# Second ternary MLP: the second row chunk quantized one tile later, and the output bias added tile by tile

**Profiler page.** The page is one execution under the profiler, slowest core; times in us unless marked ns, Lnnn a source line. Parts: engine busy times, 40 slices in busy tenths (PEclk is TensorE's granted clock), DMA queues, the critical chain, the costliest instruction groups (busy, mean ns, idle before and its releaser), DMA issues. The chain is left out here.

```text
span 907.7 us, 16965 instructions; the slowest of 8 cores (898.1 to 907.7 us)
## 1 busy us (share of the span) xinstructions
PE 685.2 (75%) x5329; PEld 349.6 (39%) x5329; DVE 665.9 (73%) x1376; ACT 539.0 (59%) x685; POOL 258.1 (28%) x246
## 2 busy tenths in 40 slices
PE   0235773356589999999874887899999998465886
PEld 0113332224455333333352476643333335244574
DVE  3578948789866999999326468599999952887632
ACT  4887872148544698777853624347777786254422
POOL 1123226456624004000002833400630000354443
PEclk9997696558889999999996997999999999678897
DMA  8995100030042101000004003310100000311000
GB/s 240 330 306 191 41 1 1 1 135 17 1 144 74 37 5 34 2 2 1 2 1 150 1 1 132 96 37 2 37 2 2 2 2 1 105 47 42 0 2 12
DMA packets 18613, 50.78 MB, mean 56 GB/s; under 512 B 3920, under 2 KB 10973, under 8 KB 15966
## 3 DMA queue, kind: packets, MB, share of 16 engines
q1 hardware_dynamic: 18520, 49.70, 17.5%
q10 hardware_dynamic: 8, 0.00, 0.0%
HBM read 45.16 MB, written 4.47 MB: 55 GB/s over the span
## 5 line engine op out<-in xcount | busy, mean ns | idle before, releaser
L2919 ACT ACTIVATE arena<-ps 128x1024 f32<-128x1024 f32 x256 | 247.9, 1022 | 74.2 <-PE ps L2773 73.4
L2867 DVE TENSOR_REDUCE arena<-ps 128x1 f32<-128x512 f32 x448 | 275.9, 683 | 9.4 <-PE ps L2743 7.1
L2789 PE MATMUL ps<-arena 128*32 128x256 f32 x2048 | 158.6, 390 | 3.4 <-issue 1.2
L2743 PE MATMUL ps<-arena 48*128 48x512 bf16 x480 | 150.4, 380 | 1.2 <-DVE arena L2864 0.8
L2773 PE MATMUL ps<-arena 49*128 49x512 bf16 x512 | 114.9, 381 | 4.8 <-ACT arena L2919 4.7
L2743 PEld LDWEIGHTS ps<-arena 48*128 48x128 bf16 x480 | 40.7, 93 | 122.8 <-issue 118.5
L2072 POOL TENSOR_TENSOR arena<-arena,neghalf 128x4 f32<-128x4 f32 (+1 forms) x12 | 16.9, 1407 | 239.3 <-DVE arena L2038 131.0
L163 ACT ACT_TABLE_LOAD x15 | 19.2, 1283 | 99.6 <-PEq L3005 22.8
L2206 PE MATMUL ps<-arena,w 128*128 128x512 bf16 (+1 forms) x244 | 63.5, 427 | 14.8 <-DVE arena L2198 12.7
L2789 PEld LDWEIGHTS ps<-arena 128*32 128x32 f32 x2048 | 43.4, 108 | 69.2 <-issue 63.8
L1455 PE MATMUL ps<-ident,arena 128*128 128x128 f32 x108 | 20.2, 346 | 49.2 <-DVE arena L1350 18.3
(11 more groups left out here) (392 smaller groups left out, 1235.5 us busy)
## 6 DMA issues: line engine op xcount, KB each, us to landing
arena<-in_ada_w SPq DMA_DIRECT2D x6, 1536.0 KB, 22.0
arena<-in_w SPq DMA_DIRECT2D x9, 1024.0 KB, 11.7
arena<-qk SPq DMA_DIRECT2D x72, 64.0 KB, 2.2
qk<-arena SPq DMA_DIRECT2D x16, 256.0 KB, 2.2
arena<-in_cond_w SPq DMA_DIRECT2D x1, 3584.0 KB, 14.7
arena<-in_w SPq DMA_DIRECT2D x3, 768.0 KB, 8.9
arena<-in_ada_w SPq DMA_DIRECT2D x1, 1792.0 KB, 10.7
arena<-in_w SPq DMA_DIRECT2D x7, 256.0 KB, 18.1
```

The source lines that it names most:

```text
L2743: return nc.tensor.matmul(m.ps[:, bank:bank + BANK], q_st[rows, s, j // 2, q * P:(q + 1) * P], k_st[rows, s, j // 2, half * BANK:(half + 1 ...
L2789: mm = nc.tensor.matmul(m.ps[32 * j:32 * j + 32, PV_BANK + cols.start:PV_BANK + cols.stop], v_st[:, h // 2 % 2, t, j, :], prob[:, step % S ...
L2867: nc.vector.tensor_reduce(maxes[:, h % 2, col, half:half + 1], m.ps[:, bank:bank + BANK], AX.X, ALU.max).then_inc(maxed.sem, 1)
L2919: nc.scalar.activation(prob[:, step % SLOTS, 2 * r:2 * r + 2, :].rearrange("p j n -> p (j n)"), m.ps[:, (2 + 2 * r) * BANK:(4 + 2 * r) * B ...
```

**Timings so far.**

| | before |
|---|---|
| median of 3 runs | 909.44 us (906.59 to 909.74) |
| profiled execution | 909.97 us, span 907.7 us |
| VectorE busy over the span | 665.9 us (73%) |
| TensorE busy over the span | 685.2 us (75%) |
| Pool busy over the span | 258.1 us (28%) |
| second ternary MLP | from about 786 to 831 us |
| VectorE busy, 788 to 793 us | 3.73 of 5.00 us |
| VectorE busy, 793 to 800 us | 5.27 of 7.00 us, TensorE's granted clock 0.50 |
| VectorE busy, 800 to 826 us | 20.97 of 26.00 us, granted clock 0.93 |
| Pool busy, 793 to 800 us | 4.66 of 7.00 us |

**Computes.**

```python
def act_quant(x):
    s = 127.0 / jnp.clip(jnp.max(jnp.abs(x), axis=-1, keepdims=True), EPS)
    return jnp.clip(jnp.round(x * s), -128, 127) / s
def bitlinear(x, w, b):
    return act_quant(x) @ weight_quant(w).T + b
def adaln(x, c, g, w, b):
    scale, shift = jnp.split(bitlinear(c[:, None, :], w, b), 2, axis=-1)
    return rmsnorm(x, g) * (1 + scale) + shift
...
xn = adaln(x, c, g2, w_ada2, b_ada2)                           # x: 1024 rows of 256
h = jax.nn.gelu(bitlinear(xn, w_fc1, b_fc1), approximate=False)  # 1024 wide
x = x + bitlinear(h, w_fc2, b_fc2)
```

**Modification.** In the stage without a gate, VectorE finds the row maxima of the second chunk and quantizes it after `hidden_row(1)` and not after `hidden_row(0)`. Pool no longer adds the output bias in two operations of four tiles, one before and one after `shift_rows(1)`; it adds it in eight operations of one tile, two at the head of each of the first four turns of its loop, ahead of the rounding of hidden tiles 0 and 1 in the third and fourth turn. The semaphore `biased` now counts tiles.

```diff
             def add_row(i):
-                dve.wait_ge(*biased.upto(i // CT + 1))
+                dve.wait_ge(*biased.upto(i + 1))
...
-                if i == 0:
+                if i == (0 if gated else 1):
                     largest_rows(1)
-                if i == (1 if gated else 0):
+                if i == 1:
                     row_quantize(1)
...
             def add_rows(i):
                 x, rows, b = m.X[:, i, :], att[:, i % 4, :], i // TB
                 pool.wait_ge(*out_ready.upto(i + 1))
+                if not gated:
+                    pool.wait_ge(*biased.upto(i + 1))
                 pool.tensor_tensor(x, x, rows, ALU.add).then_inc(added.sem, 1)
...
-            def add_bias(c):
-                x = m.X[:, c * CT:(c + 1) * CT, :]
-                pool.tensor_tensor(x, x, over_tiles(bias_down), ALU.add).then_inc(biased.sem, 1)
-                pool.wait_ge(*biased.upto(c + 1))
+            def add_bias(i):
+                x = m.X[:, i, :]
+                pool.tensor_tensor(x, x, bias_down, ALU.add).then_inc(biased.sem, 1)
 
             rows_rstd(1)
             if gated:
                 norm_rows(1)
             else:
-                add_bias(0)
                 shift_rows(1)
-                add_bias(1)
             for i in range(T + LAG + 3):
...
+                if not gated and i < T // 2:
+                    add_bias(2 * i)
+                    add_bias(2 * i + 1)
                 if not gated and LAG <= i < T + LAG:
                     quantize_hidden(i - LAG)
...
-            biased=0 if gated else CH)
+            biased=0 if gated else T)
```

**Estimate beforehand.** The prediction took VectorE as the bound in the second ternary MLP. Savings of 1.9 and 1.4 us, less 0.7 and 0.4 given back, made 2.2 us less: 907.2 us, range 904.7 to 909.9.

**Outcome.** About level: a run takes 0.19% less time than it did.

| | before | after |
|---|---|---|
| median of 20 runs each | 907.84 us | 906.22 us |
| ratio after to before | | 0.9981, 95% interval 0.9973 to 0.9990 |
| profiled execution, span | 909.97, 907.7 us | 905.57, 903.2 us |
| first film product to last output add | 40.2 us on six cores, 41.2 and 41.3 on two | 38.2 to 38.3 us on all eight |

A forecast was written before the change was run, and what follows sets the result against it.

The forecast's parts named there:

- The film products no longer slowed by Pool's bias pass: Way into the second ternary MLP: four film products take 3.68 us beside Pool's first bias pass, 1.67 without; about 1.9 us saved.
- VectorE's wait for the shift filled by reading the second tile's product: Before Pool's shift ends: the second tile's product, ready at 792.1 but read at 799.42, fills VectorE's 1.41 us wait; 1.4 saved.
- The quantization slowed by the per-tile adds: Six of eight bias adds, some 0.73 us each, run beside scale steps and four quantizing operations; 0.7 us given back.
- The way to no gain that the prediction feared: Every quantizing operation waits out one add and late Pool quantization delays following tiles: 2.9 + 1.0 against 3.3 us, so 910.0.
- The last two adds ahead of Pool's rounding: Ahead of Pool's quantization of the second tile: they need 1.46 us against 0.98 idle; about 0.4 us comes back to VectorE.
- The sum: Over the whole stage: 2.2 us less, none taken up later, since the next stage starts when this one ends.

**Why the prediction was right, and which terms were off.**

The main cause of the 1.7 us is that VectorE no longer waits behind Pool's first bias pass. Its four film products (L1653, the second chunk's tiles times their rows' norm factors and the scale) took 3.68 us with the pass beside them and 1.67 us without, on all eight cores, and Pool's shift, which hangs on them, starts 2.01 us sooner. Everything else that the change does comes to nothing in sum: 1.19 gained, 0.84 and 0.35 lost. The stage meant below is the stretch from the first film product to the last output add, 40.2 us before and 38.2 after; the gain of the rest is small only in this sum, as neither half of the change keeps the 2.0 us alone.

- **The film products no longer slowed by Pool's bias pass, forecast 1.9 us, measured 2.01.** Right (its own rows, 3.68 less 1.67, give 2.0). The prediction said that the two engines share access to SBUF and left open how; the runs show that one waits for the other to finish. In the kernel before the first of the four took 2.49 us and the other three 0.47 each: it ended at 791.82, 0.28 us after Pool's pass (791.54). With both bias passes whole behind the shift, a VectorE operation of four elements per partition took 2.38 us, 0.23 with Pool quiet, and ended with Pool's second pass. The Trainium skill, "SBUF — State Buffer", section "Who interferes with whom", says that VectorE, in an instruction with two SBUF inputs or in one of its two-port modes, contends with GpSimd (Pool in the profile) for a shared pair of SBUF ports, that whoever comes first holds it for its whole instruction while the other blocks fully, and that reductions don't take part. The traces agree with this: the waits above end about where Pool's instruction does, and the row maxima, a reduction, took 1.22 us with Pool busy and with Pool quiet.
- **VectorE's wait for the shift filled by reading the second tile's product, forecast 1.4 us, measured 1.19.** The step was right in kind and too large. What is saved is the time of the operation that is moved (1.2 us), not the wait (1.41 us); the shorter of the two counts. With the new place of the quantization alone, the third tile was read 1.19 us sooner and 0.22 us of the wait were left.
- **The quantization slowed by the per-tile adds, forecast 0.7 us, measured 0.84.** From the second chunk's row maxima to what follows its quantization it took 4.65 us, against 3.81 before. With the bias left out it took 3.07 on six cores, so the adds cost 1.6 us in all. The kernel before already paid 0.7 us to its second pass: a 128x4 scale step took 0.90 us beside it and 0.17 with Pool quiet. (The prediction set 0.14 us against the 0.90; that is the time of a 128x1 operation.) The way to no gain that the prediction feared, each quantizing operation waiting out one add of 0.73 us (2.9 us in all), did not come true: those four took 1.88 us beside the adds and 1.14 without.
- **The last two adds ahead of Pool's rounding, forecast 0.4 us lost (its own rows, 1.46 less 0.98, give 0.5): this step missed.** In the kernel after Pool rounded the second hidden tile 0.72 us after VectorE's step, as before (0.71), and nothing was lost between the fifth tile and the end. About as much, 0.35 us, was lost elsewhere, between the third and the fourth tile, and that it was as much is luck: TensorE turns the second chunk and makes the fourth product only when the chunk is quantized, both still at half its clock (1.94 and 1.91 us on the slowest core, granted clock 0.50 from 796 to 802 us), and VectorE, 2.35 us ahead of the kernel before by then, had to wait for that product, 0.28 us. Since VectorE was late by that, Pool had time for its two adds. With Pool's half of the change alone, where VectorE reached the fourth tile without that wait, the two adds did cost the forecast 0.4 us (the gain fell from 1.2 to 0.8 at the sixth tile, on the four cores where TensorE's clock rose early). The two losses stand in the same place of the pipeline and don't add: Pool's roundings of the first and the second hidden tile start 3.13 us apart both in the kernel after and with Pool's half alone, 2.76 before.
- **The sum, forecast 2.2 us less, measured 2.0 in the stage and 1.7 (0.9 to 2.5) in the whole.** Nothing was taken up later, as forecast: the next stage's first film product starts 0.41 us after the last output add, before and after. The forecast time of 907.2 us was counted from a median of 909.44 us in three runs; over 20 runs the kernel before took 907.84 us, and so the kernel after came out at 906.22.

Neither half carries it alone. With Pool's half alone the stage took 39.4 us on the four cores where TensorE's clock rose early and 39.8 to 39.9 on the others, with VectorE's half alone 39.1 to 39.4, with both 38.2, from 40.2 (41.2 and 41.3 on two cores where the clock rose late). Their whole times, 1.0012 (0.9991 to 1.0034) and 0.9999 (0.9986 to 1.0012) of the kernel before, are too coarse to show their 0.8 to 1.1 us; what tells them apart are these stretches, which agree among cores within 0.1 us at the same clock.

**What to carry to other kernels.**

Where a VectorE operation of a few elements shows microseconds of busy time, look for a Pool operation that ends with it. Put long Pool operations beside reductions (1.22 us here with Pool busy or quiet), operations with one of their two inputs in PSUM (reading a tile's product took 1.27 us beside the shift and 1.28 with Pool quiet), or VectorE's idle time, and split those that must run beside VectorE's SBUF work: of eight bias adds of 0.7 us, the six that ran beside its scale steps let them in between, at 0.57 and 0.66 us each, while two of 2.4 us held one of four elements for 2.38 us. A gain at the head of a pipeline is cut down to what the next engine can follow, here by 0.35 us; see first whether that engine has its clock.

**What the runs showed of the hardware that was not expected.**

TensorE's clock makes steps of the stage's length from core to core in one execution of one kernel. In the kernel before, six cores took 40.2 us from the first film product to the last output add, and two 41.2 and 41.3. On the one with 41.3 the timeline shows TensorE at half clock (granted clock 0.50 from 796 to 806 us) not only through the second chunk's transposes and the fourth tile's product, as on the slowest core, but also through the first hidden tile's transposes and the fifth tile's product; the eight transposes took 1.94 us here (L1849 at 801.69) and 1.07 us on the slowest core (at 805.02):

```profile
796.52 1.94 PE L1849 MATMUL ps<-ident,arena 128*128 128x128 f32 x8 [4.48 <-DVE arena L1678]
798.25 1.91 PE L1875 MATMUL ps<-w,arena 128*128 128x512 bf16 x4
801.69 1.94 PE L1849 MATMUL ps<-ident,arena 128*128 128x128 f32 x8 [1.53 <-POOL arena L1790]
803.42 1.91 PE L1875 MATMUL ps<-w,arena 128*128 128x512 bf16 x4
```

VectorE then waits 1.50 us for the fifth tile's product. The same place on the slowest core:

```profile
805.02 1.07 PE L1849 MATMUL ps<-ident,arena 128*128 128x128 f32 x8 [1.53 <-POOL arena L1790]
```

In the kernel after all eight cores took 38.2 to 38.3 us, though the first hidden tile's transposes took 1.65 to 1.67 us on four of them and 1.07 on the other four. On none of them did the clock rise as late as on the two cores before. Whether that is the change's doing or the luck of one execution stays open.
